# Two graph layers on one core: edge sums moved between iterations, and two constant products behind each dense unit

### Which function is being tuned?

```python
def layer0(h, edge_feat, src, dst, weight, weight_edge, bias):
    m = edge_feat @ weight_edge + h[src]
    agg = segment_sum(m, dst, num_segments=12500)
    deg = segment_sum(ones(200000), dst, num_segments=12500)
    agg = agg * (clip(deg, 1.0, None) ** -0.5)[:, None]
    return relu(agg @ weight + bias)

def layer1(x, edge_index, edge_weight, W, b):      # self loops of weight 1 added
    norm = dinv[row] * w * dinv[col]
    out = segment_sum((x @ W)[row] * norm[:, None], col, num_segments=12500)
    return relu(out + b)

def reference(x, src, dst, edge_attr_64, edge_weight, ...):   # dst is sorted
    h = maximum(layernorm(x), 0.0)
    x = x + layer0(h, edge_attr_64, src, dst, ...)
    h = maximum(layernorm(x), 0.0)
    return x + layer1(h, stack([src, dst]), edge_weight, ...)
```

### What was edited?

All ten edge sums of a pair B and F now go with B, one behind each gathered chunk, and none with F; A keeps five. The last one of B is added after B's loop, and the first apply of F waits for it, since `ewin` has moved from bank 5 into bank 6, where the accumulator `fl` of the applies lies. In the first layer TensorE issues two further products behind each unit, 490 columns each, of constant data (`iota_h`), into bank 5, which nothing reads at that time; they come behind the signal that hands the unit to VectorE.

```diff
--- before.py
+++ after.py
@@ -72,6 +72,7 @@
     DW = 118
     WD = 5
     WA = 3
+    BUSY = 2
     NW = NB * WD
     EW = 24
     JA = 2
@@ -79,15 +80,15 @@
     UNITS_A = [3, 3, 2, 3, 3, 2, 3, 3, 2, 2]
     UNITS_B = [4] * 8 + [2, 0]
     assert sum(UNITS_A) * JA == UA and sum(UNITS_B) == UB and JP < IT - HI
-    HE = 5
-    assert HE * (JA + 2 * NS) == HC
+    HA, HE = 5, 10
+    assert HA * JA + HE * NS == HC
     SPARE = 2
     ZEROS = sum(-(-(hi - lo) // G) for lo, hi in zip(CUTS, CUTS[1:])) + 2 * 5 + 2
-    HOT_ITEMS = U + (JA + 2 * NS) * (U + HE)
+    HOT_ITEMS = U + JA * (U + HA) + NS * (2 * U + HE)
     for n in range(2):
         used = sum(i % EF == n for i in range(HOT_ITEMS))
         assert used + SPARE == JP * (U // 2) + (n == 0) and (HOT_ITEMS - 1) % EF != 1
-    assert (U + HE) % EF == 0 and U % ES == 0 and JA == 2 and JP % 2 == 1
+    assert (U + HA) % EF == 0 and (2 * U + HE) % EF == 0 and U % ES == 0 and JA == 2 and JP % 2 == 1
     FS, FB, GS = 2 * U, 5, 4
     assert FS * FB >= NB > (FS - 1) * FB
 
@@ -223,7 +224,7 @@
 
         hb = [bank[3], bank[4]]
         fl = bank[6][:, 0:DW]
-        ewin = bank[5][0:DX, 0:EW]
+        ewin = bank[6][0:DX, 256:256 + EW]
         degs = bank[6][:, 0:2 * G].rearrange("p (g j) -> p g j", j=2)
 
         x_in = [sem(f"x_in{g}") for g in range(NBT)]
@@ -367,12 +368,12 @@
                 self.chunk = j * U
                 self.units = {"A": UNITS_A, "B": UNITS_B}.get(kind, [0] * U)
                 self.tiles, self.wd = (2, WA) if kind == "A" else (1, WD)
-                self.mixed = kind in "ABF"
+                self.edges = {"A": HA, "B": HE}.get(kind, 0)
                 self.slots = 2 if kind == "P" else EF
 
             def at(self, u):
 
-                return min(2 * u, u + HE) if self.mixed else u
+                return min(2 * u, u + self.edges)
 
             def es(self, u, hot=0):
 
@@ -380,35 +381,35 @@
 
             def hot_edges(self, u):
 
-                return self.mixed and u < HE
+                return u < self.edges
 
             def place(self, at):
 
                 slot, n = (self.slot + at) % self.slots, self.number + (self.slot + at) // self.slots
                 return slot, n + SPARE if slot < 2 and self.kind != "P" else n
 
-        HU2 = U + HE
+        IA, IBF = U + HA, 2 * U + HE
 
         def body_0():
             return Body("0", 0, 0)
 
         def body_a(k):
-            return Body("A", k + 1, k * HU2 + U, U % EF, k * (HU2 // EF) + U // EF, k * HE, k * sum(UNITS_A))
+            return Body("A", k + 1, k * IA + U, U % EF, k * (IA // EF) + U // EF, k * HA, k * sum(UNITS_A))
 
         def body_b(f):
-            base = U + JA * HU2
-            return Body("B", f * 2 + (JA + 1), f * (2 * HU2) + base, base % EF, f * (2 * HU2 // EF) + base // EF,
-                        f * (2 * HE) + JA * HE, f * UB + UA, f)
+            base = U + JA * IA
+            return Body("B", f * 2 + (JA + 1), f * IBF + base, base % EF, f * (IBF // EF) + base // EF,
+                        f * HE + JA * HA, f * UB + UA, f)
 
         def body_f(f):
-            base = U + (JA + 1) * HU2
-            return Body("F", f * 2 + (JA + 2), f * (2 * HU2) + base, base % EF, f * (2 * HU2 // EF) + base // EF,
-                        f * (2 * HE) + (JA + 1) * HE, f=f)
+            base = U + JA * IA + U + HE
+            return Body("F", f * 2 + (JA + 2), f * IBF + base, base % EF, f * (IBF // EF) + base // EF,
+                        f * HE + (JA * HA + HE), f=f)
 
         def body_p(j):
             return Body("P", j, j * U + HC, 1, j * (U // 2))
 
-        assert body_f(NS - 1).j == JP - 1 and body_p(JP).item == body_f(NS - 1).item + HU2 == HOT_ITEMS
+        assert body_f(NS - 1).j == JP - 1 and body_p(JP).item == body_f(NS - 1).item + U == HOT_ITEMS
 
         def first_group(eng, count, grp, work):
 
@@ -772,8 +773,10 @@
             def cold_item(b, u):
 
                 at = b.at(u)
-                if b.mixed and 0 < u <= HE:
+                if 0 < u <= b.edges:
                     edge_cols(b, at, b.es(u), b.chunk + u, ewin_ready, b.edge + u)
+                elif b.kind == "F" and u == 0:
+                    edge_cols(b, at, b.es(u), b.chunk + u, ewin_ready, b.edge)
                 else:
                     edge_cols(b, at, b.es(u), b.chunk + u, L0.added, b.chunk + (u - 1))
 
@@ -879,8 +882,6 @@
 
                 for u in range(U):
                     cold_item(b, u)
-                    if b.hot_edges(u):
-                        hot_item(b, u)
                     if u > 0:
                         clear(L0, b.f, u - 1)
                 clear(L0, b.f, U - 1)
@@ -1412,7 +1413,7 @@
                     dve.wait_ge(L.applied, b.f * FS + GS)
                     dve.wait_ge(L.win_zero, b.f * U + U)
                 if L is L0:
-                    dve.load(starts, hmeta[0:1, bass.ds(b.edge + M_EDGE, HE)])
+                    dve.load(starts[0:b.edges], hmeta[0:1, bass.ds(b.edge + M_EDGE, b.edges)])
                 if L is L1:
                     row_hots(b.unit, 0, b.tiles)
                     row_hots(b.unit + 1, 1, b.tiles)
@@ -1434,19 +1435,15 @@
                         add_hot(L, b.unit + at, at % 2, offs[n], b.wd)
                         at += 1
                     cold(L, b, u, U)
+                if L is L0 and b.hot_edges(U - 1):
+                    add_edges(b.edge + (U - 1), starts[U - 1], b.chunk + U)
 
             def flush_body(L, b, more):
 
                 f = b.f
                 adds = 2 if L is L0 else 1
-                if L is L0:
-                    dve.load(starts, hmeta[0:1, bass.ds(b.edge + M_EDGE, HE)])
                 for u in range(U):
                     build(L, b.chunk + (u + 1), u + 1)
-                    if L is L0 and u > 0 and b.hot_edges(u - 1):
-                        add_edges(b.edge + (u - 1), starts[u - 1], b.chunk + u)
-                    if L is L0 and b.hot_edges(u):
-                        select_edges(b.edge + u)
                     if u == U - 1 and more > U:
                         dve.wait_ge(final_ok, 1)
                     cold(L, b, u, more)
@@ -1641,6 +1638,9 @@
                         last = mm(hb[par][:, 0:NB * wd], left[:, h, n, :], vb[par][h][:, 0:NB * wd],
                                   start=(h == 0 and n == 0), stop=(h == tiles - 1 and n == parts - 1))
                 last.then_inc(L.hot_done, 1)
+                if L is L0:
+                    for _ in range(BUSY):
+                        mm(bank[5][:, 0:NW], iota_h[:, 0:P], iota_h[:, 0:NW], start=True, stop=True)
 
             def edge_sums(edge, item, slot):
 
@@ -1655,6 +1655,8 @@
                 if t == 0:
                     pe.wait_ge(L.hot_added, f * UB + (UA + UB + 2))
                     pe.wait_ge(L.flushed, f + 1)
+                    if L is L0:
+                        pe.wait_ge(edge_added, f * HE + (JA * HA + HE + 1))
                 pe.wait_ge(L.block_in[t % GS], f * (16 * FS // GS) + 16 * (t // GS + 1))
                 for b in range(t * FB, min((t + 1) * FB, NB)):
                     last = mm(fl, gs[:, t % GS, b - t * FB, :], win_a[:, b, :], start=(b == 0), stop=(b == NB - 1))
@@ -1690,8 +1692,6 @@
                     if u == U - 1 and more > U:
                         pe.wait_ge(final_ok, 1)
                     cold(L, b, u, more)
-                    if L is L0 and b.hot_edges(u):
-                        edge_sums(b.edge + u, b.item + (b.at(u) + 1), b.es(u, 1))
                     apply(L, b.f, 2 * u)
                     apply(L, b.f, 2 * u + 1)
```

### Where does the old version spend its time?

How to read it: one execution, slowest core, us unless ns; L and a number is a source line. 1 busy time by engine, 2 the same in 40 slices (tenths; PEclk the granted TensorE clock), 3 DMA queues, 4 the chain that set the end, 5 groups by cost and what they waited for, 6 DMA issues and landing times.

```text
span 3339.7 us, 63185 instructions
## 1 busy us (share of the span) xinstructions
PE 2294.7 (69%) x13918; PEld 1971.6 (59%) x13919; DVE 1714.6 (51%) x6179; ACT 938.8 (28%) x2634; POOL 2240.2 (67%) x2373
## 2 busy tenths in 40 slices
PE   1388778778778778777777356777767777665444
PEld 0376667667667667776666344666545656464444
DVE  5577245245245245154544477555765556644333
ACT  3511211211212212222222176444444444410000
POOL 6666556556556556666665776777777777777776
PEclk9755756766756756766676588888888898865555
DMA  5432544534534534544443221444334444343322
GB/s 156 114 87 80 149 111 116 151 107 121 148 103 128 149 101 128 154 116 118 114 113 103 63 62 47 129 129 129 94 95 122 129 130 122 84 127 97 88 73 72
DMA packets 525997, 372.60 MB, mean 112 GB/s; under 512 B 129432, under 2 KB 485142, under 8 KB 525602
## 3 DMA queue, kind: packets, MB, share of 16 engines
q1 hardware_dynamic: 386278, 182.23, 20.8%
q0 software_dynamic: 74496, 152.52, 16.8%
q10 hardware_dynamic: 64828, 33.67, 3.4%
HBM read 342.55 MB, written 25.67 MB: 110 GB/s over the span
## 4 chain that ended last, share of the span: by engine, by line
PE 41%; issue 17%; DVE 13%; POOL 10%; DVEq 7%; DMA 7%; ACT 3%; SPq 1%; ACTq 1%; POOLq 0%
PE bank L1553 15%; PE bank L1660 13%; POOL ring L635 10%; PE bank L1641 9%; DMA work<-h_table 4%; DVEq L1428 3%; DVE work L1362 2%; DVE work L1359 2%; DVE SS L1060 2%; DVE agg L1068 1%; PE bank L1585 1%; DVE agg L1369 1%; DVE win_a L1378 1%; PE bank L1595 1%; ACT agg L697 1%
## 5 line engine op out<-in xcount | busy, mean ns | idle before, releaser
L635 POOL DMA_INDIRECT ring<-h_table,idx x1124 | 1069.0, 951 | 639.7 <-DVE agg L1068 331.7
L635 POOL DMA_INDIRECT ring<-g_table,idx x1164 | 1101.6, 946 | 407.7 <-issue 346.0
L1553 PEld LDWEIGHTS bank<-SS,ring 128*128 128x128 f32 x4656 | 895.4, 266 | 396.3 <-issue 258.5
L1553 PE MATMUL bank<-SS,ring 128*128 128x72 f32 x4656 | 913.5, 346 | 284.7 <-DMA ring<-g_table,idx 177.8
L1068 DVE TENSOR_TENSOR agg<-agg,bank 128x72 f32 x873 | 172.3, 225 | 1023.9 <-PE bank L1553 992.4
L1660 PE MATMUL bank<-win_a,work 128*128 128x118 f32 x3528 | 507.0, 307 | 150.8 <-DMA work<-h_table 149.1
L1660 PEld LDWEIGHTS bank<-win_a,work 128*128 128x128 f32 x3528 | 479.1, 219 | 156.2 <-DMA work<-h_table 153.8
L1641 PE MATMUL bank<-work,agg 128*128 128x490 bf16 (+1 forms) x1230 | 357.5, 415 | 280.2 <-DVE work L1359 230.7
L855 ACT ACTIVATE agg<-agg 128x128 bf16<-128x128 bf16 x1230 | 394.8, 390 | 346.4 <-DVE agg L1369 297.2
L1378 DVE TENSOR_TENSOR win_a<-win_a,bank 128x490 f32 (+1 forms) x716 | 451.1, 630 | 71.5 <-PE bank L1641 67.6
L758 ACT ACTIVATE es<-ef 128x256 f32<-128x256 f32 x390 | 160.5, 412 | 813.1 <-PE bank L1650 389.5
(11 more groups left out here) (200 smaller groups left out, 1379.5 us busy)
## 6 DMA issues: line engine op xcount, KB each, us to landing
work<-h_table SPq DMA_DIRECT2D x171, 320.0 KB
work<-g_table SPq DMA_DIRECT2D x171, 320.0 KB
ef<-in_edge_attr SPq DMA_DIRECT2D x390, 128.0 KB
ring<-g_table,idx POOLq DMA_INDIRECT x1164
ring<-h_table,idx POOLq DMA_INDIRECT x1124
x_table<-work ACTq DMA_DIRECT2D x14, 448.0 KB, 2.8
g_table<-work ACTq DMA_DIRECT2D x14, 448.0 KB, 2.8
work<-x_table ACTq DMA_DIRECT2D x14, 448.0 KB
```

What stands on the lines that cost most here:

```text
L635: pool.indirect_dma_start(ring[0:rows, u, k * D:(k + 1) * D], None, table[:, :], bass.IndirectOffsetOnAxis(ap=idx[0:rows, par, u, k:k + 1] ...
L1553: last = mm(to, left, tiles[0:rows, k, :], start=(k == 0), stop=(k == K - 1))
```

### What were the times without the change?

| | before |
|---|---|
| median of 3 runs | 3341.22 us |
| lowest to highest | 3339.33 to 3345.78 us |
| profiled execution, its own time | 3341.57 us |
| its span | 3339.7 us |
| mean granted TensorE clock | 0.715 |
| busy: PE, PEld | 2294.7 us, 1971.6 us |
| busy: DVE, ACT, POOL | 1714.6 us, 938.8 us, 2240.2 us |

### Did it help?

Faster: a run takes 5.3% less time than it did.

The changed kernel took 3162.48 us (median of 4 runs, 3159.55 to 3171.40) against 3342.50 us (median of 4 runs); the ratio is 0.9466, 95% interval 0.9444 to 0.9487, so 180 us were saved.

What follows compares the result with a forecast made beforehand. GpSimd's gathers, 101 us a pair, were taken as the floor, with pairs going from 125 to about 106 us. 3341 less 171 and 5 is 3165; with the clock perhaps rising only partly, 3180 us was predicted, range 3115 to 3275.

Steps and rivals of the forecast that it cites:

- The flush: First layer's flushing iterations: without five edge chunks, each a round trip between ScalarE and TensorE, they start densely, saving 15 us.
- Building: First layer's building iterations: clock rises as in the second layer, existing work halves; perhaps 8 us shorter despite added edges.
- The floor: GpSimd in each first-layer pair: 80 gathers at 956 ns take 101 us; a pair comes to about 106 us.
- The sum: Nine first-layer pairs, each from 125 to about 106 us, save 171 us; the two iterations ahead some 5.
- 15 us held back: Whole kernel: 3180 us predicted instead of the summed 3165, since the clock may only rise partly.
- The two terms of a pair: First-layer pair: 15 us saved in its flushing iteration and perhaps 8 us in its building iteration.
- The other side: First layer: clock stays 0.50, building grows up to 40 us, flush gives back 15; kernel 3566 us; slower given 0.11.

### Why was the prediction right in its time and wrong in some of its steps?

The main cause of the 180 us is the order of SyncE's queue in the flushing iterations of the first layer. Before, each pair of block loads stood behind loads of edge features, and these waited for ScalarE to empty one of three slots, which in turn waited for an edge product of TensorE. The block loads were so issued only when TensorE was about to need them, and TensorE idled 149.1 us in all ahead of the applies; after the change, with five of the 15 edge-feature loads gone from each of these iterations, it idled 18.3 us. With nothing changed but the order of the two kinds of load, the kernel took 3161.78 us (ratio 0.9450), as fast as the whole change (3162.48 us, ratio 0.9466); with the edges moved and no constant products it took 3165.98 us (ratio 0.9469). The clock of the flush came with it: from the last unit's addition to the end of the second flush its mean was 0.75 before and 1.00 after (0.87 with the order alone changed), and the applies' own busy time fell from 507.0 to 453.0 us (471.0 with the order alone changed). With the constant products alone, where that flush ran at 0.82, it stayed at 505.5 us.

The Trainium skill says of a DMA that SyncE issues ("Perfetto Trace Analysis", section "DMA Instruction — HWDGE (DVE, Sync)") that the semaphore wait lies on the sequencer, ahead of the generation of descriptors, and that the DMA engines themselves do not wait on trn2. The trace agrees as to the first: in the kernel before, a pair of block loads whose own waits had been met was issued only at 344.81 us, behind the waiting loads of edge features, and an apply idled 5.58 us for it.

Point by point:

- The flush: five edge chunks fewer were to let it start densely and save 15 us each time. The direction and the place were right, the size was not, and the reason only half: the time from the last unit's addition to the end of the flush fell from 70.6 us (450.0 to 520.6) to 42.8 us (431.2 to 474.0) in the second pair, by 28 us. The prediction named the round trip between ScalarE and TensorE; what that round trip held up was the issue of the block loads. With the edges left where they were and the loads issued first, the same stretch took 49.4 us (428.9 to 478.3). So 21 of the 28 us are the order of the loads; the other 7 us came with the move of the edges, and building gave most of them back.
- Building: the constant products were to raise the clock as in the second layer, existing work was to halve, and building to get perhaps 8 us shorter in spite of the added edges. This is the step that failed. The clock did rise: in a building iteration from 0.50 to 0.96 with the products added alone. But the 34 units took 49.9 us from first to last addition with them and 49.5 us without, and the kernel with the products alone took 3336.92 us, 0.25% less than before (ratio 0.9975, 0.9960 to 0.9991). With the five edge sums added, building grew: 54.3 us in the changed kernel. The prediction saw VectorE close behind, but left it 8 us of room; none was found in these units. VectorE's three operations of a unit begin again every 1.0 us where nothing else comes between, before and after alike (start and duration of the first of the three, kernel before and changed kernel):

```profile
433.64 0.35 DVE L1359 TENSOR_SCALAR work<-work 128x490 bf16<-128x490 f16 x1
...
434.63 0.35 DVE L1359 TENSOR_SCALAR work<-work 128x490 bf16<-128x490 f16 x1
```

```profile
377.51 0.34 DVE L1360 TENSOR_SCALAR work<-work 128x490 bf16<-128x490 f16 x1
...
378.50 0.34 DVE L1360 TENSOR_SCALAR work<-work 128x490 bf16<-128x490 f16 x1
```

TensorE's 88% was no sign of a limit: at the high clock its work shrank and its waits for VectorE grew.
- The floor: GpSimd's gathers were to take 101 us a pair, and a pair to come to about 106 us. A pair took 106.1 us. The waits from 372 to 1217 us, of the kernel before and then of the changed one (POOL is GpSimd; "issue" is its own gap between gathers, "DVE agg" its wait for a free slot of the ring):

```profile
POOL ring L635 <- DVE agg L1068: 184.3, 77, 8.5
...
POOL ring L635 <- issue: 146.5, 464, 0.7
...
PE bank L1660 <- DMA work<-h_table: 100.8, 25, 6.0
```

```profile
POOL ring L636 <- issue: 177.4, 579, 0.6
...
PE bank L1638 <- DVE work L1363: 130.7, 81, 5.1
...
POOL ring L636 <- DVE agg L1069: 64.0, 58, 2.7
```

The windows of the same stretch, before and after:

```profile
372.00:1217.00 845.00, 663.77 (x4234) 577.44 (x4234) 378.07 (x1262) 170.41 (x472) 514.45 (x541) 0.65 0.47 125
```

```profile
372.00:1217.00 845.00, 672.49 (x5584) 551.74 (x5585) 440.25 (x1463) 201.61 (x556) 603.90 (x637) 0.94 0.55 150
```

Before, GpSimd was busy or in its own gaps for 514.5 + 146.5 = 661 of 845 us; after, for 603.9 + 177.4 = 781 us. In a pair that is 98.9 and 98.1 us against the 101 predicted, so the gathers are the same, and its wait for a slot fell from 27.6 to 8.0 us (184.3 and 64.0 us over the 6.69 and 7.96 pairs that lie in 845 us). The difference of 19.5 us is nearly all of the 20.3 us by which a pair shrank, as it must be where GpSimd's own work stays the same: it shows how near a pair has come to that work, not what shortened it. With the edges moved but the products left out, the waits are the same (177.7 and 63.9 us, at a mean clock of 0.67 instead of 0.94). So at either clock GpSimd, which feeds the pair, is within 8 us of its own time, and VectorE paces the units: TensorE's wait for VectorE's one-hot matrix is 130.7 us at the mean clock 0.94 and 76.9 us at 0.67, while its busy time in the stretch fell from 738.3 to 672.5 us with the products included, so most of what the clock freed became waiting. In the second pair's flush TensorE was busy for 39.6 of the 42.8 us after the change, at a DMA share of 0.92. Which of these would set the time if another were made faster wasn't tried.

- The sum: nine pairs were to give 171 us and the two iterations ahead 5, with 15 us held back in case the clock rose only partly. Eight pairs gave 8 x 20.3 = 162 us, and up to the end of the first flush 24.7 us had been gained, 3.8 of them in the two iterations ahead (their last unit was added at 264.0 instead of 267.8 us). The two terms of a pair, 15 and 8 us, make 23, and 19 were taken by GpSimd's floor; that this came near the truth was luck, because two errors cancelled. In the second pair the flush gave some 13 us more than expected, and building, from the end of one flush to its last unit, some 14 less: 62.8 us instead of 56.8, so 6 us of growth where 8 of saving were expected. The 15 us held back were not needed.
- The other side: had the clock stayed low, building was to grow by up to 40 us and the kernel to take 3566 us. The clock rose, so this did not come up; the 230 us of constant products lay beside VectorE's time at the high clock.

Open: at the ninth flush the kernel with edges moved and products added is 6.6 us ahead of that without products (1217.5 against 1224.1 us), and at the end of the span they are level (3159.5 and 3159.4 us). Where the lead goes in the iterations behind wasn't followed; in the times the two can't be told apart (ratios 0.9466 and 0.9469).

### What carries over to other kernels?

Here a load that waited for nothing itself was held until the loads ahead of it in the same engine's program had been issued. Where one queue carries loads with different releasers, put those first that the busy engine needs next; the sign here was an engine that idled "<- DMA" by about the same time at each step (4.89, 5.58 and 5.00 us at the first three), with the load issued just before. Before raising the clock of an engine that looks 88% busy, see what ends its waits: if another engine paces it, the higher clock lowers the busy share and not the time. A change of two parts should be run part by part, since here one of them gave all of the 5.3%, and the other 0.25% when made alone and nothing measurable on top.

### What did the runs show of the hardware?

TensorE with 40.24 us of records in 45 us was granted the clock 0.50, and with two more products behind each unit, 34.53 us in 45 us, 0.96. So here the busy share didn't tell the clock: at the low clock the same product takes longer (594 against 403 ns), and its records look busier. The constant products were busy for 229.9 us and cost nothing that the times show.
